# Two GpSimd norms moved three steps, 16-bit one-hot rows for one expert, and w2's first quarter loaded behind the stores and a table

## The chip, the core and the metric

The kernel runs on one core of a Trainium2 chip. The metric is the device time of one execution, in microseconds. Five engines work side by side and meet at semaphores: TensorE (PE, matrix products), the vector engine (DVE), ScalarE (ACT), GpSimd (POOL) and SyncE (SP), which issues most of the DMA transfers. Each engine takes its own instructions in the order in which the program gives them.

## The reference

x is 8 x 256 tokens of 512 channels. First comes a gated recurrence along the sequence (`wkv`), then a mixture of four experts in which each expert takes its 512 best tokens:

```python
x = x + tanh(g_xattn) * wkv(time_decay, time_first, layernorm(x), ctx)
n = layernorm(x).reshape(2048, 512)
logits = n @ Wg + bg
top_vals, top_idx = top_k(logits, 2)          # the other two experts get probability 0
probs = softmax(logits kept only at top_idx)
out = 0
for i in range(4):
    score = where(expert i is in top_idx, probs[:, i], -inf)
    sel_p, sel_idx = top_k(score, 512)        # ties: the earlier token
    p = where(isfinite(sel_p), sel_p, 0)
    h = gelu(n[sel_idx] @ W1[i])              # 512 -> 2048
    out = out.at[sel_idx].add(h @ W2[i] * p)  # 2048 -> 512
x = x + tanh(g_ffn) * out
```

## The kernel before

**Stage A, the recurrence (about 0 to 88 us).** The 2048 tokens are 16 tiles of 128, `t` 0 to 15, in five groups of 2, 4, 4, 4 and 2 tiles. A unit or step `u` is one group times one of four channel blocks, 20 steps in all. In each step TensorE transposes rows, DVE scans and adds, ScalarE does logarithms and exponentials, and POOL multiplies (`quotient`, L1231; `m_rows`, L1222). The residual rows x1 come back from PSUM through ScalarE (`take_rows`, `sum_squares`), which also sums their squares. The second layernorm's rows, xn2, are made by `norm2(t)` on POOL (L1259) for tiles 0 to 9, at the steps that the table `NORMS2` gives (tiles 8 and 9 behind the last step), and by `last_norm2(t)` on ScalarE (L1145) for tiles 10 to 15.

**SP's queue** is one program in order: a wait, an issue, the next wait. For each group it stores x1 (`store_x1`, L548) into the result and xn2 (`store_xn2`, L557) into a table in device memory, from which tokens are gathered later. `first_w2(k, ...)` (L564) loads a quarter, 1 MB, of expert 0's w2 into `rows`, over x1 tiles that are already stored. The order is: x1 and xn2 of groups 0 to 2; the first quarter; x1 of groups 3 and 4; xn2 of groups 3 and 4; the second and third quarter; a wait for gathered tokens; the fourth quarter.

**Stage B, lists (about 88 to 112 us).** DVE finds expert 0's threshold in six rounds, makes flags and prefix sums (with small TensorE products), and so gets for each token its place in the list: `posi`, split into `slot_b` (place modulo 128) and `slot_a` (place divided by 128). `slots(e)` makes `put` (values at their slot) and two halves of `hot`, the one-hot rows (L1786): for each token a row of 128 numbers that is 1 at its place. TensorE multiplies `hot` by `put` (L762) into the list, DVE copies it out (`take_list`), and POOL gathers the listed tokens with four indirect transfers (`gather`, L1300).

**Start of expert 0 (about 101 to 130 us).** ScalarE's order around the change is: `last_norm2` for six tiles (L1145), a copy, `w2_magnitudes(0, (0,))` (L1106; the sum of magnitudes of w2's first quarter, behind a wait for its landing), `w1_high(0)` (L1085; four pieces of the high half of w1), `w2_magnitudes(0, (1,))`, a copy, then `tok_hi` (L1165) with the third and fourth quarters' magnitudes between. TensorE's order is: the list product (L762), a count for the other experts' threshold (L745), a wait for all four pieces of `w1_high`, four warming matmuls (L780), another count, four more warming matmuls, the transposes of the gathered tokens (L797), expert 0's first products (`first_group`, L805; `first_up`, L842), and then its second product and the other experts (L877, L862, L890).

**Memory.** `arena` is reused: in stage A the decay rows lie in its words 4096 to 8191, later the low half of w2. `hot` lies at its end.

The lines of ScalarE's order that the prediction's steps turn on:

```python
w2_magnitudes(0, (0,))
w1_high(0)
w2_magnitudes(0, (1,))
act.wait_ge(g_lanes, 1)
```

Of the kernel before, what the change touches and what calls it, by code (L numbers as in the profile page):

```python
# [19 lines left out]
P = 128  # L20
BATCH, SEQ, D = 8, 256, 512
# [3 lines left out]
TT = N // P  # L25
CT = D // P
HT = H // P
# [29 lines left out]
BF16 = mybir.dt.bfloat16  # L57
I32 = mybir.dt.int32
U32 = mybir.dt.uint32
RMAX = bass.bass_isa.ReduceOp.max  # L60
# [6 lines left out]
EXACT0 = 3  # L67
C_ALL = C_NEXT0 + EXACT0
S_TD, S_GATE, S_WG, S_BG = 0, 2 * CT, 2 * CT + 2, 2 * CT + 2 + CT * E
S_ALL = S_BG + E  # L70
# [40 lines left out]
SCALES2 = {7: 0, 13: 1, 17: 2}  # L111
NORMS2 = {8: (0,), 9: (1,), 14: (2,), 15: (3,), 16: (4,), 17: (5,), 18: (6,), 19: (7,)}
SUMS = (11, 14, 15)
# [15 lines left out]
def constant_table():  # L129
    t = np.zeros((P, C_ALL), np.float32)  # L130
    t[:, C_ID:C_ID + P] = np.eye(P)
    t[:, C_TRI:C_TRI + P] = np.triu(np.ones((P, P)), 1)
    t[:, C_GRP:C_GRP + P] = np.kron(np.ones((Q, Q)), np.kron(np.eye(E), np.ones((LANES, LANES))))
    t[:, C_ONE:C_ONE + LANES] = np.tile(np.eye(LANES), (P // LANES, 1))
    t[:, C_IOTA:C_IOTA + P] = np.arange(P)
    t[:, C_TOK:C_TOK + TT] = np.arange(TT)[None] * P + np.arange(P)[:, None]
    t[:, C_RESET:C_RESET + 2 * E * TT] = (np.arange(2 * E * TT) % TT != 0)
    lane = np.arange(P, dtype=np.int32)[:, None] % LANES
    t[:, C_LANE:C_ONE0] = np.concatenate([lane << shift(r) for r in range(ROUNDS)], 1).astype(np.int32).view(np.float32)
    t[:, C_ONE0:C_LANE0] = np.tile(np.eye(LANES0), (P // LANES0, 1))  # L140
    lane = np.arange(P, dtype=np.int32)[:, None] % LANES0
    for r in range(EXACT0):
        t[:, C_NEXT0 + r] = (lane[:, 0] << shift0(r + 1)) - ones0(r)
    t[:, C_LANE0:C_NEXT0] = np.concatenate([lane << shift0(r) for r in range(ROUNDS0)], 1).astype(np.int32).view(np.float32)
    return t


def program(nc, x, ctx_in, w1, w2, scalars, consts, out):
# [11 lines left out]
    with stack:  # L160
# [31 lines left out]
        def part(home, at, dims, dt=F32):  # L192
            cols = math.prod(dims)
            words = cols * (2 if dt in (F16, BF16) else 4) // 4
            v = home[:, at[0]:at[0] + words]
            at[0] += words
            v = v if dt == F32 else v.bitcast(dt)
            if len(dims) == 2:
                return v.rearrange("p (a b) -> p a b", a=dims[0])
            if len(dims) == 3:  # L200
                return v.rearrange("p (a b c) -> p a b c", a=dims[0], b=dims[1])
            return v
# [45 lines left out]
        beside = [at[0]]  # L248
        tok_rows_hi = part(arena, [at[0]], (ST, D), F16)
        hot = part(arena, at, (TT, P), F16)  # L250
        assert at[0] <= 24 * 1024
        counted = [beside[0]]
# [47 lines left out]
        pos = sb("pos", [P, 2, E, TT])  # L300
        posi = sb("posi", [P, E, TT], I32)
        slot_a = sb("slot_a", [P, E, TT], I32)
        slot_b = sb("slot_b", [P, E, TT], I32)
# [211 lines left out]
        def _(sp):  # L515
# [11 lines left out]
            sp.dma_start(c_sb[:, a:b, :], rows_of(c_v, a, b)).then_inc(s_c[1], 16)  # L527
            sp.dma_start(cst[:, C_TRI:], consts[:, C_TRI:]).then_inc(s_cst, 16)
            a, b = FIRST[2], FIRST[3]
# [36 lines left out]
            for g in range(NG - 2):  # L566
                store_x1(g)
                store_xn2(g)
            first_w2(0, (0, 1))
            store_x1(NG - 2)  # L570
            store_x1(NG - 1)
            store_xn2(NG - 2)
            store_xn2(NG - 1)
            first_w2(1, (2,))
            first_w2(2, (3,))
# [20 lines left out]
        def _(pe):  # L596
# [162 lines left out]
            for t in range(TT):  # L759
                if t % (TT // 2) == 0:  # L760
                    pe.wait_ge(b_hot, t // (TT // 2) + 1)
                last = nc.tensor.matmul(ps[:, PI, 0:ST * 4], hot[:, t, :], put[:, 0, t, :], start=t == 0, stop=t == TT - 1)  # L762
            last.then_inc(b_hotused, 1)
# [598 lines left out]
        def _(dve):  # L1362
# [290 lines left out]
            for r in range(ROUNDS0):  # L1653
# [29 lines left out]
                if EXACT0 <= r < ROUNDS0 - 1:  # L1683
# [16 lines left out]
                                                flags[:, :, 0, :], ALU.add, ALU.mult))  # L1700
            step(nc.vector.scalar_tensor_tensor(posi[:, 0, :], pos[:, 0, 0, :], FAR, pos[:, 1, 0, :], ALU.add, ALU.add))
            nc.vector.tensor_scalar(slot_b[:, 0, :], posi[:, 0, :], P - 1, None, ALU.bitwise_and).then_inc(b_dve, 1)
            step(nc.vector.tensor_scalar(slot_a[:, 0, :], posi[:, 0, :], 7, None, ALU.logical_shift_right), 2)
            step(nc.vector.tensor_tensor(in_a[:, 0, :, :], slot_a[:, 0, :].unsqueeze(2).to_broadcast([P, TT, ST]),
                                         cst[:, C_IOTA:C_IOTA + ST].unsqueeze(1).to_broadcast([P, TT, ST]), ALU.is_equal))
# [71 lines left out]
            def slots(e):  # L1777
# [6 lines left out]
                for n in range(2):  # L1784
                    half = slice(n * TT // 2, (n + 1) * TT // 2)
                    nc.vector.tensor_tensor(hot[:, half, :],  # L1786
                                            cst[:, C_IOTA:C_IOTA + P].unsqueeze(1).to_broadcast([P, TT // 2, P]),
# [214 lines left out]
```

## Time and profile before

| | us |
|---|---|
| median of 3 runs | 463.74 (463.54 to 463.96) |
| the profiled execution | 463.81 |
| its span, first to last instruction | 461.8 |
| TensorE busy | 412.7 (89% of the span) |
| ScalarE busy | 313.2 (68%) |
| DVE busy | 284.7 (62%) |
| POOL busy | 112.2 (24%) |

The rows further down are read so. In a row of a timeline the first number is the start in us from the span's start, the second how long the instructions of the row took, then engine, line, operation, what is written and read, and how many they are; in brackets stands how long the engine had been idle before and what released it. PE is a matmul, PEld a weight load, SPq an issue in SP's queue. A row of issues has the size of one transfer and the time from its issue to its landing. PEclk in a row of windows is TensorE's granted clock as a share of full speed.

### The profile page before, as it was taken

Reading aid. Unit: us, or ns where it says so; the run is one execution under the profiler, and the core shown is the slowest. Engines: PE = TensorE matmul, PEld = TensorE weight load, DVE = VectorE, ACT = ScalarE, POOL = GpSimd, SP = SyncE. Lnnn points to the kernel's source line nnn. Section 1 sums busy time; section 2 is a strip of 40 time slices with the busy share of each in tenths; the row PEclk is TensorE's granted clock in tenths of the full one; section 3 lists DMA queues with packets and bytes.
Section 4 is the critical chain, followed back from the end, with each engine's and each line's share of the span. In section 5 each row is a group of like instructions: output and inputs, shape, how many; then the busy total and the mean of one; then the engine's idle time right before and its main releaser. Section 6 shows DMA issues by size and latency. Waiting matters only on the chain.

```text
span 461.8 us, 7153 instructions
## 1 busy us (share of the span) xinstructions
PE 412.7 (89%) x2067; PEld 203.9 (44%) x2067; DVE 284.7 (62%) x582; ACT 313.2 (68%) x491; POOL 112.2 (24%) x130
## 2 busy tenths in 40 slices
PE   2589898533999999999999999999999999999992
PEld 1444454211844444444444444444444444444472
DVE  7999899898599966655753192456517445550010
ACT  6799899998588783847778780777879057760000
POOL 0788766603100003620003221100132110001121
PEclk9999999955899999999999999999999999999997
DMA  7975120698401746895003959300195510001212
GB/s 257 367 319 229 45 92 1 251 343 278 153 1 50 315 170 217 164 246 206 0 0 126 350 86 320 120 0 1 46 380 114 73 24 0 0 0 14 33 23 24
DMA packets 36327, 62.80 MB, mean 136 GB/s; under 512 B 14352, under 2 KB 14736, under 8 KB 34256
## 3 DMA queue, kind: packets, MB, share of 16 engines
q1 hardware_dynamic: 32064, 53.32, 33.3%
q0 software_dynamic: 3808, 8.65, 9.4%
q10 hardware_dynamic: 432, 0.54, 0.3%
q8 instruction: 12, 0.20, 0.2%
q14 instruction: 11, 0.09, 0.1%
HBM read 46.78 MB, written 12.58 MB: 129 GB/s over the span
## 4 chain that ended last, share of the span: by engine, by line
PE 76%; DVE 7%; issue 2%; POOL 1%; ACT 1%; DVEq 0%; POOLq 0%
PE ps L877 34%; PE ps L862 27%; PE ps L842 7%; PE ps L805 2%; PE ps L890 2%; DVE arena L1388 1%; DVE arena L1659 1%; PE ps L668 1%; POOL arena L1231 1%; PE ps L625 1%; DVE arena L1419 1%; DVE arena L1786 0%; PE ps L797 0%; PE ps L645 0%; PE ps L614 0%
## 5 line engine op out<-in xcount | busy, mean ns | idle before, releaser
L877 PE MATMUL ps<-arena 128*128 128x512 f16 x720 | 156.5, 379 | 0.0
L862 PE MATMUL ps<-arena,early 128*128 128x512 f16 x576 | 124.8, 379 | 0.0
L877 PEld LDWEIGHTS ps<-arena 128*128 128x128 f16 x720 | 69.9, 98 | 83.6
L862 PEld LDWEIGHTS ps<-arena,early 128*128 x576 | 56.4, 98 | 67.9
L1128 ACT ACTIVATE arena<-ps,up 128x512 f32<-128x512 f32 x64 | 43.8, 684 | 58.2 <-PE ps L862 40.8
L1838 DVE SCALAR_TENSOR_TENSOR arena<-arena,h_down 128x512 f32 x48 | 36.1, 751 | 58.5 <-ACT arena L1131 58.5
L1309 POOL DMA_INDIRECT result<-arena,idx x15 | 27.7, 1847 | 175.3 <-DVE arena L1866 113.8
L1131 ACT ACTIVATE arena<-arena,h_down 128x512 f32 x64 | 46.2, 722 | 8.7 <-ACT arena L1128 0.2
L1817 DVE SCALAR_TENSOR_TENSOR early<-w_raw,down,early 128x2048 f16<-128x2048 f32 x16 | 37.0, 2346 | 18.8 <-ACT early L1085 18.8
L1134 ACT ACTIVATE arena<-rows,down x64 | 45.2, 706 | 0.0
L1866 DVE TENSOR_SCALAR arena<-ps,yscale 128x512 f32<-128x512 f32 x15 | 11.2, 747 | 50.6 <-PE ps L877 39.3
L1085 ACT ACTIVATE early<-w_raw,down 128x2048 f16<-128x2048 f32 x16 | 30.7, 1990 | 13.7 <-DVE down L1592 13.7
L1300 POOL DMA_INDIRECT arena<-xn_table,idx x16 | 16.5, 1034 | 96.2 <-DVE plist L1800 92.6
L1388 DVE TENSOR_TENSOR_SCAN arena<-arena,ps 128x1024 f32<-128x1024 f32 (+1 forms) x20 | 37.1, 1854 | 0.0
L1841 DVE SCALAR_TENSOR_TENSOR arena<-rows,down,arena x48 | 35.8, 745 | 0.2 <-issue 0.2
L1106 ACT ACTIVATE arena<-rows 128x2048 bf16<-128x2048 f32 x16 | 30.4, 1900 | 1.6 <-issue 1.6
L842 PE MATMUL ps<-arena,early 128*128 128x512 f16 x144 | 31.4, 379 | 0.0
L614 PE MATMUL ps<-cst,early 128*128 128x128 f32 x64 | 13.0, 318 | 13.4 <-ACT early L951 8.2
L1093 ACT ACTIVATE arena<-w_raw 128x2048 bf16<-128x2048 f32 x12 | 22.8, 1898 | 2.9 <-DVE arena L1848 1.8
L1231 POOL TENSOR_TENSOR arena<-arena 128x512 f32<-128x512 f32 (+1 forms) x19 | 20.4, 1074 | 11.3 <-ACT arena L1016 10.8
L842 PEld LDWEIGHTS ps<-arena,early 128*128 128x128 f16 x144 | 13.7, 98 | 16.7 <-DVE early L1817 0.4
L614 PEld LDWEIGHTS ps<-cst,early 128*128 128x128 f32 x64 | 7.6, 154 | 26.2 <-issue 17.1
(238 smaller groups left out, 479.9 us busy)
## 6 DMA issues: line engine op xcount, KB each, us to landing
w_raw<-in_L_ffn_W SPq DMA_DIRECT2D x4, 4096.0 KB, 14.1
rows<-in_L_ffn_W SPq DMA_DIRECT2D x3, 4096.0 KB, 17.6
rows<-in_L_ffn_W SPq DMA_DIRECT2D x4, 1024.0 KB, 9.2
result<-rows SPq DMA_DIRECT2D x3, 1024.0 KB, 8.6
early<-in_ctx SPq DMA_DIRECT2D x2, 1024.0 KB, 6.5
rows<-in_x SPq DMA_DIRECT2D x2, 1024.0 KB, 11.6
xn_table<-arena SPq DMA_DIRECT2D x4, 512.0 KB, 5.7
xn_table<-arena SPq DMA_DIRECT2D x2, 1024.0 KB, 5.2
```

Source lines behind the costliest of these rows:

```text
L842: last = nc.tensor.matmul(ps[:, PH[q], :], w[:, k, b * P:(b + 1) * P], t[:, k, :], start=n == 0, stop=n == 3 * CT - 1)
L862: last = nc.tensor.matmul(ps[:, PH[q], :], w[:, k, at], t[:, k, :], start=n == 0, stop=n == 3 * CT - 1)
L877: last = nc.tensor.matmul(ps[:, PY[s % 2], :], h[:, t, s * P:(s + 1) * P], w[:, t, :], start=t == 0 and n == 0, stop=t == HT - 1 and n == 2)
L1085: nc.scalar.activation(w1_hi[:, k, :], w1_raw[:, k, :], ACT.Copy, scale=down[:, 0:1]).then_inc(c_w1hi, 1)
L1106: nc.scalar.activation(spent[:, k % 2, :], some, ACT.Abs, scale=1.0 / (HT * D // CT), accum_out=wmax[:, 1, k:k + 1]).then_inc(c_w2sum, 1)
L1128: nc.scalar.activation(h_f[:, q, :], ps[:, PH[q], :], ACT.Gelu, scale=up[:, 0:1]).then_inc(c_gelu, 1)
L1131: nc.scalar.activation(h_hi[:, bass.ds(at, 1), :].rearrange("p a d -> p (a d)"), h_f[:, q, :], ACT.Copy, scale=h_down[:, 0:1]).then_inc(c_ ...
L1134: nc.scalar.activation(w2_hi[:, bass.ds(at, 1), :].rearrange("p a d -> p (a d)"), w2_raw[:, bass.ds(at, 1), :].rearrange("p a d -> p (a d) ...
L1388: nc.vector.tensor_tensor_scan(state[:, u % 2, 1:size + 1], decay[:, u % CT, 0:size], pair(u, 0, size), 0.0, ALU.mult, ALU.add).then_inc(s ...
L1817: nc.vector.scalar_tensor_tensor(w1_lo[:, :, some], w1_raw[:, :, some], down[:, 0:1], w1_hi[:, :, some], ALU.mult, ALU.subtract).then_inc( ...
L1838: nc.vector.scalar_tensor_tensor(row(h_lo), h_f[:, q, :], h_down[:, 0:1], row(h_hi), ALU.mult, ALU.subtract).then_inc(c_hlo, 1)
L1841: nc.vector.scalar_tensor_tensor(row(w2_lo), row(w2_raw), down[:, 1:2], row(w2_hi), ALU.mult, ALU.subtract).then_inc(c_w2lo, 1)
```

## The change

1. `NORMS2`: the norms of tiles 0 and 1 go from steps 8 and 9 to steps 11 and 12 of POOL's order.
2. Expert 0's place numbers are 16-bit integers (`posi_0`, `slot_a0`, `slot_b0`) instead of 32-bit. Its one-hot rows `hot_0` lie with the token index innermost, and are made by comparing `slot_b0` with a table `slot_numbers` of 16-bit integers instead of comparing `slot_b` with a row of float numbers. TensorE reads `hot_0[:, :, t]`, with a step of 16 elements, instead of `hot[:, t, :]`. The other experts stay as they were.
3. The table, 4 KB on each of 128 partitions, is new in the constants. SP loads it into arena words 4096 to 5119, behind the last xn2 store and a wait for the last scan. DVE waits for it (`s_id` at 32) before expert 0's one-hot rows.
4. w2's first quarter is issued behind that table instead of ahead of the x1 stores of groups 3 and 4. ScalarE's order is not touched.

```diff
-NORMS2 = {8: (0,), 9: (1,), 14: (2,), 15: (3,), 16: (4,), 17: (5,), 18: (6,), 19: (7,)}
+NORMS2 = {11: (0,), 12: (1,), 14: (2,), 15: (3,), 16: (4,), 17: (5,), 18: (6,), 19: (7,)}
...
+    slots = np.ascontiguousarray(np.broadcast_to(np.repeat(np.arange(P, dtype=np.int16), TT)[None], (P, P * TT)))
+    return np.ascontiguousarray(np.concatenate([t, slots.view(np.float32)], 1))
...
+        hot_0 = part(arena, [at[0]], (P, TT), F16)
         hot = part(arena, at, (TT, P), F16)
+        slot_numbers = part(arena, [HT * D // 2], (P, TT), I16)
...
-            first_w2(0, (0, 1))
             store_x1(NG - 2)
             store_x1(NG - 1)
             store_xn2(NG - 2)
             store_xn2(NG - 1)
+            sp.wait_ge(s_scan, UNITS)
+            sp.dma_start(arena[:, HT * D // 2:HT * D // 2 + C_SLOTS], consts[:, C_ALL:]).then_inc(s_id, 16)
+            first_w2(0, (0, 1))
             first_w2(1, (2,))
...
-                last = nc.tensor.matmul(ps[:, PI, 0:ST * 4], hot[:, t, :], put[:, 0, t, :], start=t == 0, stop=t == TT - 1)
+                last = nc.tensor.matmul(ps[:, PI, 0:ST * 4], hot_0[:, :, t], put[:, 0, t, :], start=t == 0, stop=t == TT - 1)
...
+                    if isinstance(e, int) and e == 0:
+                        dve.wait_ge(s_id, 32)
+                        nc.vector.tensor_tensor(hot_0[:, :, half], slot_numbers[:, :, half],
+                                                slot_b0[:, half].unsqueeze(1).to_broadcast([P, P, TT // 2]),
+                                                ALU.is_equal).then_inc(b_hot, 1)
+                        continue
```

## Rows read from the trace of the kernel before

**Rows 1.** The page: shares of the span in the chain that ended last.

```profile
PE 76%; DVE 7%; issue 2%; POOL 1%; ACT 1%; DVEq 0%; POOLq 0%
```

**Rows 2.** The chain in order of time: start us, us, what.

```profile
108.15 2.28 DVE arena L1786 x2
...
112.51 0.20 PE ps L745
...
118.59 1.91 PE ps L805 x16
```

**Rows 3.** Timeline, ScalarE, 96 to 119 us.

```profile
96.66 4.34 ACT L1145 ACTIVATE arena<-rows,nb,r_all 128x512 f32<-128x512 f32 x6
...
101.41 1.91 ACT L1106 ACTIVATE arena<-rows 128x2048 bf16<-128x2048 f32 x1
...
104.77 7.68 ACT L1085 ACTIVATE early<-w_raw,down 128x2048 f16<-128x2048 f32 x4 [1.36 <-DVE down L1592]
...
117.86 1.07 ACT L1165 CAST arena<-ps 128x512 f16<-128x512 f32 x2 [3.02 <-PE ps L797]
```

**Rows 4.** Timeline, TensorE, 112 to 115 us.

```profile
112.55 1.87 PE L780 MATMUL ps<-early 128*128 128x512 f16 x4
114.63 0.19 PE L745 MATMUL ps<-g_spot_t,group 128*128 128x8 f16 x1 [0.21 <-DVE g_spot_t L1732]
```

**Rows 5.** Timeline, SP's issues, 89 to 102 us, by short windows.

```profile
89.38 1.53 SPq L564 DMA_DIRECT2D rows<-in_L_ffn_W  x1
90.95 1.92 SPq L548 DMA_DIRECT2D result<-rows  x1
...
99.67 0.37 SPq L557 DMA_DIRECT2D xn_table<-arena  x1
101.07 0.37 SPq L557 DMA_DIRECT2D xn_table<-arena  x1
```

**Rows 6.** Issues, by short windows: tiles, queue, count, KB each, us to landing.

```profile
rows<-in_L_ffn_W SPq DMA_DIRECT2D x1, 1024.0 KB, 9.6
...
result<-rows SPq DMA_DIRECT2D x1, 512.0 KB, 10.0
...
xn_table<-arena SPq DMA_DIRECT2D x1, 1024.0 KB, 5.9
...
xn_table<-arena SPq DMA_DIRECT2D x1, 512.0 KB, 5.7
...
rows<-in_L_ffn_W SPq DMA_DIRECT2D x2, 1024.0 KB, 9.4
...
rows<-in_L_ffn_W SPq DMA_DIRECT2D x1, 1024.0 KB, 5.4
...
result<-rows SPq DMA_DIRECT2D x1, 1024.0 KB, 4.2
```

**Rows 7.** Windows: engines busy (instructions), PEclk, DMA share, and last GB/s.

```profile
96.00:104.00 8.00, 2.25 (x9) 1.24 (x9) 7.44 (x40) 7.40 (x10) 0.00 (x0) 0.50 1.03 394
104.00:106.50 2.50, 0.42 (x3) 0.24 (x3) 2.18 (x15) 1.73 (x1) 0.00 (x0) 0.50 0.94 238
```

**Rows 8.** Timeline, DVE and TensorE's weight loads, 107 to 110 us.

```profile
107.72 0.42 DVE L1779 TENSOR_TENSOR put<-in_a,vals 128x256 f16<-128x256 f16 x1
...
108.07 2.35 DVE L1786 TENSOR_TENSOR arena<-cst,slot_b 128x1024 f16<-128x1024 f32 x2
109.34 0.29 PEld L762 LDWEIGHTS ps<-put,arena 128*128 128x128 f16 x8 [3.25 <-DVE arena L1786]
```

**Rows 9.** Timeline, POOL, 51 to 69 us.

```profile
51.19 0.78 POOL L1259 TENSOR_SCALAR arena<-rows,neg,r_all 128x512 f32<-128x512 f32 x1
...
63.37 1.28 POOL L1231 TENSOR_TENSOR arena<-arena 128x512 f32<-128x512 f32 x1 [1.05 <-ACT arena L1016]
...
66.96 1.27 POOL L1231 TENSOR_TENSOR arena<-arena 128x512 f32<-128x512 f32 x1 [1.08 <-ACT arena L1016]
```

**Rows 10.** Window 50 to 90 us: us, then PE, PEld, DVE, ACT, POOL busy.

```profile
50.00:90.00 40.00, 33.46 (x175) 17.82 (x174) 36.55 (x59) 38.73 (x103) 27.74 (x34) 1.00 0.25 91
```

More of the change, by code:

```diff
@@ L58 @@
 I32 = mybir.dt.int32
+I16 = mybir.dt.int16
 U32 = mybir.dt.uint32
@@ L68 @@
 C_ALL = C_NEXT0 + EXACT0
+C_SLOTS = P * TT // 2
 S_TD, S_GATE, S_WG, S_BG = 0, 2 * CT, 2 * CT + 2, 2 * CT + 2 + CT * E
@@ L144, in constant_table @@
     t[:, C_LANE0:C_NEXT0] = np.concatenate([lane << shift0(r) for r in range(ROUNDS0)], 1).astype(np.int32).view(np.float32)
-    return t
+    slots = np.ascontiguousarray(np.broadcast_to(np.repeat(np.arange(P, dtype=np.int16), TT)[None], (P, P * TT)))
+    return np.ascontiguousarray(np.concatenate([t, slots.view(np.float32)], 1))
 def program(nc, x, ctx_in, w1, w2, scalars, consts, out):
@@ L193, in part @@
             cols = math.prod(dims)
-            words = cols * (2 if dt in (F16, BF16) else 4) // 4
+            words = cols * (2 if dt in (F16, BF16, I16) else 4) // 4
             v = home[:, at[0]:at[0] + words]
@@ L301, in program @@
         posi = sb("posi", [P, E, TT], I32)
+        posi_0 = sb("posi_0", [P, TT], I16)
+        slot_a0 = sb("slot_a0", [P, TT], I16)
+        slot_b0 = sb("slot_b0", [P, TT], I16)
         slot_a = sb("slot_a", [P, E, TT], I32)
@@ L527, in _ @@
             sp.dma_start(c_sb[:, a:b, :], rows_of(c_v, a, b)).then_inc(s_c[1], 16)
-            sp.dma_start(cst[:, C_TRI:], consts[:, C_TRI:]).then_inc(s_cst, 16)
+            sp.dma_start(cst[:, C_TRI:], consts[:, C_TRI:C_ALL]).then_inc(s_cst, 16)
             a, b = FIRST[2], FIRST[3]
@@ L1700, in _ @@
                                                 flags[:, :, 0, :], ALU.add, ALU.mult))
[L1701 to L1704, printed above, removed]
+            step(nc.vector.scalar_tensor_tensor(posi_0[:, :], pos[:, 0, 0, :], FAR, pos[:, 1, 0, :], ALU.add, ALU.add))
+            nc.vector.tensor_scalar(slot_b0[:, :], posi_0[:, :], P - 1, None, ALU.bitwise_and).then_inc(b_dve, 1)
+            step(nc.vector.tensor_scalar(slot_a0[:, :], posi_0[:, :], 7, None, ALU.logical_shift_right), 2)
+            step(nc.vector.tensor_tensor(in_a[:, 0, :, :], slot_a0[:, :].unsqueeze(2).to_broadcast([P, TT, ST]),
                                          cst[:, C_IOTA:C_IOTA + ST].unsqueeze(1).to_broadcast([P, TT, ST]), ALU.is_equal))
@@ L1996 @@
     arrays["in_constants"] = constant_table()
-    args.append(nc.dram_tensor("in_constants", (P, C_ALL), F32, kind="ExternalInput").ap())
+    args.append(nc.dram_tensor("in_constants", (P, C_ALL + C_SLOTS), F32, kind="ExternalInput").ap())
     args.append(nc.dram_tensor("result", (BATCH, SEQ, D), F32, kind="ExternalOutput").ap())
```

## The prediction

> **What bounds the kernel now.** I read four views, in this order. First the page's shares of the chain that ended last: 76% is TensorE [rows 1], so what counts is when TensorE's long unbroken run starts. Then the chain in order of time [rows 2]: it goes through the vector engine's one-hot rows (108.15 us), a small TensorE count (112.51) and expert 0's first product (118.59), and from there to the end it is TensorE without a gap worth naming. Whatever moves the point 118.59 moves the end by as much; nothing before it matters unless it moves that point.
>
> Third, each engine's own sequence just before that point, since a chain shows one releaser only. TensorE starts its warming matmuls at 112.55 [rows 4]. In the code they stand behind a wait for all four pieces of w1_hi, and ScalarE finishes these at 104.77 + 7.68 = 112.45 [rows 3]. So two things arrive together: the list work that the chain names (112.51) and ScalarE's w1_hi, which the chain does not name, 0.1 us before it. ScalarE's order is the point of the case: six last norms, a copy, **the magnitudes of w2's first quarter (L1106, at 101.41)**, then w1_hi (L1085), the second quarter's magnitudes, a copy, tok_hi. It did not wait for the first quarter, because that had landed by 89.38 + 9.6 = 99.0 [rows 5, 6] (rows 6 are, in order: the first quarter; x1 of tiles 14 and 15; xn2 of 10 to 13; xn2 of 14 and 15; the second and third quarter; the fourth; and x1 of tiles 2 to 5, which went alone at 64.6); w1_hi itself waited 1.36 us for its scale. Fourth, the SP queue and its transfers: from 96 to 104 us the DMA engines are full at 394 GB/s [rows 5, 7].
>
> **The change part by part.** Base of the sum: the profiled execution, 463.81 us, of which 461.8 is span; it stands 0.07 above the median 463.74, so differences carry over as they are.
>
> *First quarter of w2 behind the stores and the table.* ScalarE's code is not touched: the magnitudes of the first quarter still stand ahead of w1_hi, on an engine that takes its work in order. So the quarter's landing now decides when w1_hi starts, if it lands later than 104.77 - 1.9 = 102.9 (1.9 is that instruction's own time [rows 3]). Its issue comes behind the last two stores of xn2, which wait for ScalarE's norms, 96.66 to 101.0, and are issued at 99.67 and 101.07 [rows 3, 5]. So the quarter is issued at about 102, where three transfers are ahead of it in SP's queue. I work out the landing from rows:
> 1. The store of tiles 10 to 13 took 5.9 us in a full queue, and a store of the same size took 4.2 us in an empty one [rows 6]. In the kernel before, the x1 store ahead of it landed at about 92.9 + 10.0 = 102.9 (it is issued where the one at 90.95 ends [rows 5]); with the 1 MB quarter gone from ahead of it (2.6 us at 394 GB/s [rows 7]) that becomes 100.3, so the queue is nearly empty and the store lands at 99.67 + 4.2 = 103.9.
> 2. Behind it come 0.5 MB (tiles 14, 15), 0.5 MB (the table) and 1 MB (the quarter), 2.1 million bytes: 5.3 us at 394 GB/s, that is 109.2. Around the end of the stores the rate was 238 GB/s for 2.5 us [rows 7], which loses 1.0 us against 394: 110.2. I take 109.8, a little to the late side, since stores stand ahead here too.
> 3. w1_hi ends at 109.8 + 1.9 + 7.68 = 119.4 instead of 112.45: **+6.9 us**. TensorE's second list count waited 0.21 us for the vector engine between the two groups of warming matmuls [rows 4]; that wait goes, since the vector engine is long done. Net **+6.7 us**.
>
> Bounds of the landing: 102.0 + 5.4 = 107.4 if it goes as the fourth quarter did (5.4 [rows 6]), which gives +4.3; and 111.8 if the last store lands as late as now (101.07 + 5.7 = 106.8), the 1.57 million bytes behind it move at 394 GB/s (4.0) and 1.0 us is lost, which gives +8.7. Later quarters cost nothing: the second is needed at 119.4 and lands some 2.7 us behind the first; the fourth waits for gathered tokens, as now.
>
> Does the wait get absorbed later? Behind w1_hi ScalarE did the second quarter and the copy and then waited 3.02 us for TensorE's transposes [rows 3], which stand behind two groups of warming matmuls; all of that keeps its distance from w1_hi and moves with it. From 118.59 TensorE had no gap to give back. I count none.
>
> *16-bit one-hot rows.* Two comparisons of 1024 elements take 2.35 us [rows 8]. No row shows a 16-bit integer comparison. The nearest with 16-bit data on all sides is the product put, 256 elements in 0.42 us [rows 8], no faster for each element. So the gain lies between nothing and about half, 1.1 us; the four small steps before it keep their count and size. The strided weight loads can cost more than the present 0.29 us for eight [rows 8]. Every part of this lies under the 6.7 us for which TensorE now waits on w1_hi, so I cost it at nothing; without that cover it would be worth up to -1.1. The Trainium skill says (VectorE: DVE Perf Modes, Mode 2×_1P) that a two-tensor operation on 16-bit data with step 1 handles two elements a cycle, which speaks for the full 1.1; by that rule the sum is the same as long as the quarter is late.
>
> *The table and its wait.* The table is 512 KB on SP's queue ahead of the quarter; its time is in step 2. The vector engine now waits for it before the one-hot rows; behind that wait stand the list, the counts, and so the gathers on POOL and TensorE's list product. It lands at about 103.9 + 2.7 = 106.6, with the slow stretch 107.6; the vector engine gets there at 107.72 + 0.42 = 108.1 [rows 8]. Even 5 us late it would lie under the wait for w1_hi. The constants' other load keeps its bytes.
>
> *Two norms three steps later.* norm2 of tile 0, 0.78 us, leaves 51.19, ahead of step 9's quotient, and goes behind step 11's scales, into the 1.05 us in which POOL waited for ScalarE (63.37); tile 1 goes into the 1.08 us before 66.96, so neither makes a quotient late [rows 9]. What is freed cannot reach the end: ScalarE was busy 38.73 of the 40 us from 50 to 90 [rows 10], with gaps of some 0.03 us between dependent instructions, and its sequence leads to the router and the list. I take 0 of 0.78; -0.8 is the bound. The moved norms' store (512 KB, was at 55.22) now goes at about 67 and holds the x1 store behind it on SP by some 2 us; the queue is empty there and nobody needs either before 84.
>
> **Sum:** 6.9 - 0.2 + 0 + 0 = +6.7; 463.74 + 6.7 = **470.4 us**.
>
> **The rivals.**
> - *The quarter isn't held by the queue.* It would land as fast as the lone 1 MB store, 102.0 + 4.2 = 106.2, giving w1_hi at 115.8, +3.1 net: 466.8. For it: the queue is nearly empty by 100. Against it: the second and third quarters, issued right behind the same stores, took 9.4 us on average [rows 6], and two more transfers of 0.5 MB stand ahead. The Trainium skill (DMA: Bandwidth & Descriptors, Anatomy of one DMA) gives a fixed 2.0 us plus bytes at 436 GB/s for one DMA of the GpSimd path; worked out for 1 MB that is an estimate of 4.4 us, which is this rival's time; the 9.4 us speak against it here. Chance 0.07.
> - *The queue is slower than I think.* If the whole 1.57 million bytes behind the last store (106.8) went at the 238 GB/s of the slow stretch, the quarter would land at 113.4 and the end be +10.3: 474.0. Chance 0.04.
> - *Faster: the list is what TensorE waits for, and the quarter is in time.* Place: the two comparisons; price: up to 1.1 us from halving them, of which 0.1 is had while w1_hi ends at 112.45 and more only if w1_hi also comes earlier, as it would by the 0.8 us of the norms. That gives 463.74 - 0.9 = 462.8. It decides from the point that the quarter lands before 102.9. The last store ahead of it is issued at 101.07, so 1 MB would have to be issued and to land within 1.8 us, where the quickest took 4.2; or the whole stage before would have to end 7 us earlier, with only 0.8 to be had. Chance 0.03, a third of which for a draw.
>
> **How the numbers follow.** Forecast 0.86, rivals 0.07, 0.04 and 0.03. A measurement of this kernel can tell about 0.2% (0.9 us) from no change. Faster 0.02, same 0.01, slower 0.97. The range takes the bounds of the landing, +4.1 to +8.7: 467.8 to 472.4; it leaves out the slow queue and most of the unheld quarter, and some of the forecast's own spread.
>
> **What would show it.** Right: ScalarE's first L1106 no longer at 101.41 but near 110, after some 8 us of idle; L1085 starting near 111.7; TensorE's warming matmuls near 119.5 instead of 112.55; the first product near 125.3; and the same unbroken TensorE run to the end. The table's landing comes before 108, and step 9's quotient starts 0.7 earlier on POOL while ScalarE's norms at 96.66 stay where they are. Wrong: L1106 starting before 106 (queue), w1_hi starting without a wait for the first quarter, or ScalarE's norms more than 1 us earlier (the norms' gain does reach the list).

## The result and the profile after

The kernel after takes 470.76 us (median of 4 runs, 470.44 to 470.99), the kernel before beside it on the same chip 463.85: the ratio is 1.0144, 95% interval [1.0125, 1.0162]. The profiled execution took 470.79 us, 468.8 of it span, against 461.8 before.

The chain of the page, the line that answers to [rows 1]:

```profile
PE 73%; ACT 7%; issue 3%; DVE 2%; DMA 2%; POOL 1%; SPq 1%; DVEq 0%; POOLq 0%; ACTq 0%
```

ScalarE has gone from 1% to 7% and DMA has come in with 2%. Where they sit is shown by the chain in order of time (start us, us, what), the kernel after:

```profile
103.67 9.25 DMA rows<-in_L_ffn_W
...
112.92 1.36 ACT early L1095
...
120.55 1.89 PE ps L790 x4
...
125.87 1.91 PE ps L815 x16
```

The one-hot rows and the list, which [rows 2] showed at 108.15 and 112.51, are gone from it. In their place stand w2's first quarter, ScalarE's w1_hi (L1095, L1085 before) and the warming matmuls (L790, L780 before), which now begin only when w1_hi is done.

The engines' own sequences, the timeline of the kernel after (start us, us, engine, line, operation; in brackets the idle time before and its releaser). ScalarE:

```profile
96.33 4.34 ACT L1155 ACTIVATE arena<-rows,nb,r_all 128x512 f32<-128x512 f32 x6
...
110.92 1.91 ACT L1116 ACTIVATE arena<-rows 128x2048 bf16<-128x2048 f32 x1 [9.75 <-DMA rows<-in_L_ffn_W]
...
112.83 7.66 ACT L1095 ACTIVATE early<-w_raw,down 128x2048 f16<-128x2048 f32 x4
...
125.14 1.07 ACT L1175 CAST arena<-ps 128x512 f16<-128x512 f32 x2 [2.29 <-PE ps L807]
```

Against [rows 3] the norms start within 0.33 us of where they did, the first quarter's magnitudes 9.5 us later, behind 9.75 us of idle time, and w1_hi 8.06 us later, no longer waiting for its scale. TensorE:

```profile
108.68 1.27 PE L772 MATMUL ps<-put,arena 128*128 128x16 f16 x16 [2.84 <-DVE arena L1798]
...
120.55 1.89 PE L790 MATMUL ps<-early 128*128 128x512 f16 x4 [8.76 <-ACT early L1095]
122.23 0.21 PE L755 MATMUL ps<-g_spot_t,group 128*128 128x8 f16 x1
122.30 1.87 PE L790 MATMUL ps<-early 128*128 128x512 f16 x4
123.96 1.36 PE L807 MATMUL ps<-cst,arena 128*128 128x128 f32 x8
125.87 1.91 PE L815 MATMUL ps<-arena,early 128*128 128x256 f16 x16 [0.55 <-ACT arena L1175]
```

The wait of 8.76 us stands where the engine waited for nothing worth naming [rows 4]; the 0.21 us ahead of the second count are gone. The first product is 7.28 us later than in [rows 2], the span 7.0 us longer.

The queue. SP's issues by timeline, the kernel after:

```profile
101.16 1.22 SPq L582 DMA_DIRECT2D arena<-in_constants  x1
...
102.47 1.15 SPq L572 DMA_DIRECT2D rows<-in_L_ffn_W  x1
```

and the issues of those stretches (tiles, queue, count, KB each, us to landing), in order the last xn2 store, the table, the first quarter:

```profile
xn_table<-arena SPq DMA_DIRECT2D x1, 512.0 KB, 4.9
arena<-in_constants SPq DMA_DIRECT2D x1, 512.0 KB, 6.7
...
rows<-in_L_ffn_W SPq DMA_DIRECT2D x1, 1024.0 KB, 8.3
```

The last store, issued at 100.74, landed at 105.6; the table at 107.9; the quarter at 102.47 + 8.3 = 110.8.

### The profile page after: what moved, and what is told of

The parts are those of the page before. It is cut to its first block, busy times and chain, and to the rows that moved or that the text cites. A ratio compares the mean times of both kernels' runs of the same rounds, so it can differ in the third digit from the quotient of the medians.

```text
span 468.8 us, 7154 instructions
## 1 busy us (share of the span) xinstructions
PE 413.3 (88%) x2067; PEld 204.4 (44%) x2067; DVE 283.8 (61%) x582; ACT 312.9 (67%) x491; POOL 112.2 (24%) x130
## 4 chain that ended last, share of the span: by engine, by line
PE 73%; ACT 7%; issue 3%; DVE 2%; DMA 2%; POOL 1%; SPq 1%; DVEq 0%; POOLq 0%; ACTq 0%
PE ps L887 33%; PE ps L872 27%; PE ps L852 7%; PE ps L815 2%; PE ps L900 2%; DMA rows<-in_L_ffn_W 2%; ACT early L1095 2%; DVE arena L1398 1%; ACT arena L1052 1%; ACT rows L988 1%; ACT arena L1155 1%; PE ps L790 1%; ACT arena L1023 1%; POOL arena L1241 1%; ACT square L995 0%
## 5 line engine op out<-in xcount | busy, mean ns | idle before, releaser
L887 PEld LDWEIGHTS ps<-arena 128*128 128x128 f16 x720 | 69.9, 98 | 83.6
L1095 ACT ACTIVATE early<-w_raw,down 128x2048 f16<-128x2048 f32 x16 | 30.7, 1989 | 12.4 <-DVE down L1602 12.4
L852 PE MATMUL ps<-arena,early 128*128 128x512 f16 x144 | 31.4, 379 | 0.0
L852 PEld LDWEIGHTS ps<-arena,early 128*128 128x128 f16 x144 | 13.7, 98 | 16.7 <-DVE early L1833 0.4
```

What stands on the lines that cost most here:

```text
L852: last = nc.tensor.matmul(ps[:, PH[q], :], w[:, k, b * P:(b + 1) * P], t[:, k, :], start=n == 0, stop=n == 3 * CT - 1)
L887: last = nc.tensor.matmul(ps[:, PY[s % 2], :], h[:, t, s * P:(s + 1) * P], w[:, t, :], start=t == 0 and n == 0, stop=t == HT - 1 and n == 2)
L1095: nc.scalar.activation(w1_hi[:, k, :], w1_raw[:, k, :], ACT.Copy, scale=down[:, 0:1]).then_inc(c_w1hi, 1)
```

## The experiments

Lines in the experiments' traces differ by a few from those of the kernel they start from. Where a landing is given, it is the start of the issue plus the time to landing. All times are medians, each with the ratio to the kernel before beside it.

### Which of the edits costs the time

**The kernel after, with the quarter back in its old place.**

```diff
+            first_w2(0, (0, 1))
             store_x1(NG - 2)
...
-            first_w2(0, (0, 1))
             first_w2(1, (2,))
```

> The changed kernel with one thing undone: w2's first quarter is issued at its old place, ahead of the x1 stores of groups 3 and 4; the table stays behind the last xn2 store. Theory (ScalarE's wait for the quarter is the whole loss): ScalarE's L1116 runs without a wait near 101, w1_hi starts near 104.4 on its scale, and the time falls from 470.8 to between 463.2 and 464.0. Rival (the table, the vector engine's wait for it, or the strided weight loads cost it): the time stays above 468. If the table lands later than the 107.9 of the changed kernel, the one-hot rows wait for it here, up to 1.5 us, and the time could end near 464.5.

Measured 463.04 us, 0.9987 [0.9977, 0.9996]. The place of the quarter is the whole loss; the rest of the change is a small gain, 0.8 us by the medians and 0.6 by the ratio (0.2 to 1.1). TensorE's timeline in this kernel:

```profile
112.31 1.89 PE L790 MATMUL ps<-early 128*128 128x512 f16 x4 [0.60 <-ACT early L1095]
...
117.16 1.91 PE L815 MATMUL ps<-arena,early 128*128 128x256 f16 x16 [0.55 <-ACT arena L1175]
...
126.33 0.32 PE L729 MATMUL ps<-cst,wtop 128*128 128x128 f32 x1 [1.13 <-DVE wtop L1826]
...
130.06 1.25 PE L852 MATMUL ps<-arena,early 128*128 128x512 f16 x5
```

The first product comes 1.43 us before that of [rows 2], but L852 at 130.06 stands where its counterpart (L842) stood in the kernel before, at 130.15. In between lies a wait of 1.13 us for `wtop`, the scale of w2, which needs the magnitudes of all four quarters. ScalarE took the fourth at 124.08, when it had landed (issued at 117.3, 6.7 us). So most of the gain at the first product was swallowed by the next late thing; in this one profiled execution the span is 0.3 us shorter than before.

**The kernel before, with the quarter alone moved**, behind the last xn2 store; no table, no 16-bit rows, no moved norms.

```diff
-            first_w2(0, (0, 1))
             store_x1(NG - 2)
...
             store_xn2(NG - 1)
+            first_w2(0, (0, 1))
```

> The kernel before with one thing done: the first quarter goes behind the last xn2 store; no table, old one-hot rows, old norms. Theory: the quarter lands about 3.4 us behind the last store (as the second quarter did in the kernel before), at about 109, w1_hi ends near 118.6, and the time is between 467.5 and 469.5, so most of the 7 us; the rest of the 7 is the table ahead of the quarter. Rival (the list side costs it): the time stays within 0.5 us of 463.8.

Measured 471.15 us, 1.0154 [1.0135, 1.0172]. The move alone costs the whole loss, and here the expectation missed: without the table's 512 KB ahead of it the quarter landed no earlier (101.52 + 9.6 = 111.1). ScalarE's timeline:

```profile
111.29 1.91 ACT L1106 ACTIVATE arena<-rows 128x2048 bf16<-128x2048 f32 x1 [9.80 <-DMA rows<-in_L_ffn_W]
```

**The kernel after, quarter ahead of the table.**

```diff
+            first_w2(0, (0, 1))
             sp.wait_ge(s_scan, UNITS)
             sp.dma_start(arena[...], consts[:, C_ALL:]).then_inc(s_id, 16)
-            first_w2(0, (0, 1))
```

> The changed kernel with the table and the quarter exchanged in SP's queue. Theory: the quarter lands about 2 us earlier, near 109, the table some 3 us later, near 111, so the list is 3 us later but lies under ScalarE's wait: the time falls by about 2 us to between 468.3 and 469.5. Rival (the list and the gathers behind the table set the start of TensorE's run): the time rises by about 3 us, to 473 or more.

Measured 470.65 us, 1.0150 [1.0129, 1.0170]: no 2 us earlier, as I had expected, and no later either. TensorE's timeline:

```profile
112.77 1.27 PE L772 MATMUL ps<-put,arena 128*128 128x16 f16 x16 [6.61 <-DVE arena L1798]
...
120.48 1.89 PE L790 MATMUL ps<-early 128*128 128x512 f16 x4 [4.60 <-ACT early L1095]
```

The table landed at 112.0, so the list product came 4.1 us later than in the kernel after, and the warming matmuls at the same time: a list 4 us late is covered by the wait for w1_hi. The quarter landed at 110.7, within 0.1 us of where it landed behind the table.

This kernel has the norms moved, the one above has not, and that settles the norms. POOL's quotient of step 11, the quarter moved alone:

```profile
59.40 1.28 POOL L1231 TENSOR_TENSOR arena<-arena 128x512 f32<-128x512 f32 x1 [2.99 <-ACT arena L1016]
```

and with the norms moved too:

```profile
59.40 1.28 POOL L1241 TENSOR_TENSOR arena<-arena 128x512 f32<-128x512 f32 x1 [3.31 <-ACT arena L1026]
```

The same 59.40, only with a longer wait for ScalarE ahead of it. ScalarE's last norms begin at 96.64 in the one and 96.63 in the other.

### Why the quarter lands at 111 whatever the table does

**The quarter alone, next quarter held** until the first has landed (a rival: the loads behind it take its bandwidth).

```diff
             first_w2(0, (0, 1))
+            sp.wait_ge(s_w2q[0], 16)
             first_w2(1, (2,))
```

> The kernel before with the first quarter behind the last xn2 store (as in the run with the quarter alone, where it landed at 111.1), and SP now waits for its landing before it issues the second quarter. Theory (transfers of one queue run into one another, so that the later quarters take bandwidth from the first): the first quarter lands near 109 and the time falls by about 2 us to 468.5 to 469.7. Rival (only the slow stretch between the stores and the first load holds it): it still lands between 110.5 and 111.5 and the time stays between 470.5 and 471.7.

Measured 470.76 us, 1.0155 [1.0138, 1.0172]; landing 101.74 + 9.3 = 111.0, where the rival of the expectation had it. The loads behind it are not what holds the quarter. With them gone the windows (stretch, its length, then five engines' busy time, PEclk, DMA share, GB/s) show the quarter's own end:

```profile
108.00:109.00 1.00, 0.00 (x0) 0.00 (x0) 1.00 (x2) 0.00 (x0) 0.80 (x1) 0.50 0.54 199
109.00:110.00 1.00, 0.39 (x8) 0.29 (x8) 1.00 (x2) 0.00 (x0) 0.00 (x0) 0.50 0.43 152
110.00:111.00 1.00, 0.26 (x8) 0.26 (x8) 0.69 (x1) 0.00 (x0) 0.00 (x0) 0.50 0.59 174
```

In these last three us the 16 DMA engines are busy about half of the time. Not all of that is the quarter: split by queue, 109 to 111 us (queue, packets, MB, share of the 16 engines), most is a gather of GpSimd on q0, and SP's queue q1, with the quarter, has next to nothing left to move:

```profile
q0 software_dynamic: 72, 0.25, 41.2%
q1 hardware_dynamic: 39, 0.07, 9.8%
```

It looks as if the transfer waited for the last of its parts while the others were done. The gather is not what holds it in general: in the kernel after, and in those with the quarter alone or issued late, q0 moves nothing before 111 us, and the quarter lands at the same time. The Trainium skill (DMA: Bandwidth & Descriptors, Queues, rings and completion order) says that one copy is split over up to 16 rings, each worked through in its own order; a landing set by the slowest ring agrees with a share of 9.8%, but no view here shows single rings.

**The quarter alone, issued only when the last store has landed.**

```diff
+            sp.wait_ge(s_xn2st[NG - 1], 16 * len(runs(FIRST[NG - 1], FIRST[NG])))
             first_w2(0, (0, 1))
```

> The kernel before with the first quarter behind the last xn2 store, and SP now waits for that store's landing (near 106.0) before it issues the quarter, so that no load is in flight while the stores end. Theory (loads in flight beside the ending stores make the slow stretch at 104 to 107 us): the stretch goes, the quarter lands about 4.5 to 5.5 us after its issue, at 110.5 to 111.5, no later than without the wait although it is issued 4.5 us later, and the time stays at 470.5 to 471.7. Rival (queue order alone counts and the stretch is of the stores' own making): it lands 2 us or more later and the time is above 472.5.

Measured 471.52 us, 1.0171 [1.0154, 1.0188]. Issued at 105.59, 4 us later, the quarter landed at 110.9, at the same time as in the others and as expected. So the 4 us in which it stood queued behind the stores bought it nothing. The expectation's reason was not borne out: the slow stretch did not go, an empty one took its place. The windows of this kernel:

```profile
105.00:106.00 1.00, 0.04 (x2) 0.07 (x2) 0.86 (x8) 0.00 (x0) 0.10 (x1) 0.50 0.00 0
106.00:107.00 1.00, 0.17 (x2) 0.06 (x2) 0.86 (x5) 0.00 (x0) 0.17 (x1) 0.50 0.15 47
107.00:108.00 1.00, 0.00 (x0) 0.00 (x0) 0.90 (x5) 0.00 (x0) 1.00 (x1) 0.50 0.60 221
108.00:109.00 1.00, 0.00 (x0) 0.00 (x0) 1.00 (x2) 0.00 (x0) 0.22 (x1) 0.50 1.06 412
```

Two us pass from the issue until anything like the full rate flows.

**The last two xn2 stores cut to a sixteenth**, in the kernel after and in the one with the quarter alone moved. The other channels of these rows are filled with older rows; the edit of the first pair:

```diff
+                if g == 1:
+                    sp.dma_start(xn2_v[:, 10:14, :], x_sb[:, 2:6, :]).then_inc(s_fill, 16)
+                    sp.dma_start(xn2_v[:, 14:16, :], x_sb[:, 4:6, :]).then_inc(s_fill, 16)
+                    sp.wait_ge(s_fill, 32)
+                cols = D if g < NG - 2 else D // 16
                 for i, j in runs(a, b):
-                    sp.dma_start(xn2_v[:, i:j, :], xn2[...]).then_inc(s_xn2st[g], 16)
+                    sp.dma_start(xn2_v[:, i:j, 0:cols], xn2[..., 0:cols]).then_inc(s_xn2st[g], 16)
```

> The kernel after, with the last two xn2 stores (tiles 10 to 15) cut to 32 of 512 channels, so 64 and 32 KB for each issue instead of 1 MB and 0.5 MB; the other channels of these rows in the gather table are filled at about 67 us from older rows, so this kernel leaves out the true second norm of those tokens. Table, quarter and every wait stay. Theory (the ending stores are what the loads behind them lose their time to): the quarter, issued at 102.5 as now, has only the 0.5 MB table ahead and lands at the latest as the fourth quarter did, 5.4 us after its issue, at 107.2 to 107.9 instead of 110.8; time 467.2 to 468.2. Rival (a transfer issued here lands at 111 whatever stands ahead, as in the four kernels so far): landing 110.5 to 111, time 470.8.

> The kernel before with the first quarter alone behind the last xn2 store, no table, and the last two xn2 stores cut to 32 of 512 channels in the same way (the true second norm of tiles 10 to 15 is left out). Theory (ending stores): nothing of size is ahead of the quarter, issued at 101.5; it lands 4.2 to 5.4 us later, at 105.7 to 106.9 instead of 111.1, w1_hi ends at 115.3 to 116.5; with 0.7 us given back behind it as in the kernel after, time 466.0 to 467.2. Rival: landing about 111, time 471.2.

Measured 470.20 us, 1.0129 [1.0108, 1.0149], and 469.15 us, 1.0112 [1.0095, 1.0129]; landings 110.8 and 108.8. Neither tells the theories apart: the fill was issued at 83.6 us, not at 67 as the text above has it, its wait held back the stores of 83 to 93 us, and the engines were full with those until 103. So the cut stores' place was taken by others, and the last of all stores landed at 104.8 and 104.7. What the windows do show is the same dip behind the end of those stores, in the second kernel:

```profile
103.00:104.00 1.00, 0.83 (x4) 0.43 (x3) 0.90 (x5) 0.00 (x0) 0.00 (x0) 0.50 1.21 237
104.00:105.00 1.00, 0.21 (x1) 0.10 (x1) 0.86 (x7) 0.00 (x0) 0.03 (x1) 0.50 0.72 74
```

**The same pair, with the fill behind the first xn2 store**, where the queue stands idle, so that no other store moves.

```diff
+                if g == NG - 2:
+                    sp.wait_ge(s_fill, 48)
+                cols = D if g < NG - 2 else D // 16
...
+                if g == 0:
+                    for i in (10, 12, 14):
+                        sp.dma_start(xn2_v[:, i:i + 2, :], x_sb[:, 0:2, :]).then_inc(s_fill, 16)
```

> As the kernel e11 (the kernel after with the last two xn2 stores cut to 64 and 32 KB; the true second norm of tiles 10 to 15 is left out), but the older rows are filled into the table behind the first xn2 store, at about 67 us, where the queue stands idle until 83 us, so that no x1 store is moved. In e11 the fill held the stores of 83 to 93 us back by 3 to 6 us, and the DMA engines were busy with them until 103, so it did not test the theory. Theory (stores that end just ahead of the loads cost them time): from 97 us the queue is empty, the 0.5 MB table and the quarter start into it at 101.5 and 102.5; the quarter lands at 106.5 to 107.9, the time is 466.7 to 468.2. Rival (about 111 whatever stands ahead): 470.8.

> As the kernel e12 (the kernel before with the quarter alone behind the last xn2 store, the last two xn2 stores cut to 64 and 32 KB; the true second norm of tiles 10 to 15 is left out), with the fill behind the first xn2 store, where the queue is idle. Theory (ending stores): the quarter, issued at about 101.5, goes into an empty queue and lands 4.2 to 5.4 us later, at 105.7 to 106.9; time 465.5 to 467.0. Rival (about 111 whatever stands ahead): 471.2.

Measured 469.16 us, 1.0109 [1.0092, 1.0127], and 467.15 us, 1.0070 [1.0054, 1.0087]. The rival (111 whatever stands ahead) is out: the quarter landed at 109.1 and 107.6. Both landings are later than the theory said, by 1.2 and 0.7 us against its late end. Issues of the second kernel, the last store and the quarter:

```profile
xn_table<-arena SPq DMA_DIRECT2D x1, 32.0 KB, 1.5
...
rows<-in_L_ffn_W SPq DMA_DIRECT2D x1, 1024.0 KB, 5.5
```

and its windows:

```profile
102.00:103.00 1.00, 0.00 (x0) 0.00 (x0) 0.93 (x4) 0.04 (x1) 0.00 (x0) 0.50 0.21 33
103.00:104.00 1.00, 0.85 (x5) 0.74 (x5) 0.88 (x8) 0.00 (x0) 0.10 (x1) 0.50 0.34 86
104.00:105.00 1.00, 0.29 (x2) 0.00 (x0) 0.95 (x4) 0.00 (x0) 0.60 (x1) 0.50 1.00 326
```

The 33 GB/s of the first us are not the quarter. All packets that start in it are small, those of the 32 KB store:

```profile
DMA packets 272, 0.03 MB, mean 33 GB/s; under 512 B 272, under 2 KB 272, under 8 KB 272
```

So 1 MB, issued at 102.06 into a queue that is empty but for that store, takes 5.5 us: it moves nothing in the first us, 86 GB/s in the second, 326 in the third. Put together ("late fill" is the pair whose older rows were written at 83.6 us):

| kernel | ahead of the quarter | quarter issued | store ahead landed | quarter landed |
|---|---|---|---|---|
| after | stores, table | 102.47 | 105.6 | 110.8 |
| quarter alone | stores | 101.52 | 106.0 | 111.1 |
| quarter, then table | stores | 101.50 | 106.0 | 110.7 |
| next quarter held | stores | 101.74 | 106.2 | 111.0 |
| stores waited for | none in the queue | 105.59 | 105.6 | 110.9 |
| small stores, late fill, table | other stores, table | 102.81 | 104.8 | 110.8 |
| small stores, late fill, alone | other stores | 101.76 | 104.7 | 108.8 |
| small stores, table | table | 102.10 | 102.6 | 109.1 |
| small stores, alone | nothing | 102.06 | 103.1 | 107.6 |

In the first five the quarter lands 4.7 to 5.3 us after the last store, nearly what it takes alone in an empty queue (5.3 to 5.5): standing in the queue hid hardly any of its start. The 1.5 MB of stores cost it 3.5 us where it goes alone (111.1 against 107.6). This is no exact rule. With the late fill the quarter alone landed 4.1 us after the last store, and in the kernel before the second quarter, queued behind the same stores, landed 3.4 us after the last of them (101.49 + 8.7 = 110.2 against 106.8). The table ahead costs 1.5 us in the empty queue, 2.0 with the late fill, and nothing behind the full stores. That the table moves in the time that the quarter's start would take anyway would explain the nothing, but that is argued, not shown, and why it costs 2.0 us behind the other stores stays open. Each landing is that of one profiled execution, and the four times of a kernel lie up to 1.6 us apart, so differences of less than about 1 us between single landings tell little.

### What stands behind the wait

**The kernel after, w1_hi ahead of the quarter's magnitudes** on ScalarE: the quarter stays late, and nothing waits for it.

```diff
-            w2_magnitudes(0, (0,))
             w1_high(0)
+            w2_magnitudes(0, (0,))
             w2_magnitudes(0, (1,))
```

> The changed kernel with ScalarE's order turned: w1_high(0) ahead of the magnitudes of w2's first quarter; SP's order, table and list as changed. Theory: nothing that TensorE needs stands behind the quarter any more, w1_hi runs from 104.4 to 112.1, the warming starts there, and the time is between 462.9 and 463.9 although the quarter still lands near 111. Rival (the late w2 loads crowd the gathers' transfers or hold the list): the time stays above 466. A second way to lose: both magnitudes behind w1_hi fill ScalarE's 3.0 us of idle before tok_hi, up to +0.5.

Measured 466.31 us, 1.0061 [1.0039, 1.0082]: 4.5 us of the loss are back, but 2.5 us above the kernel before remain. It is the rival of the expectation that came out. TensorE's timeline:

```profile
112.56 1.89 PE L790 MATMUL ps<-early 128*128 128x512 f16 x4 [0.58 <-ACT early L1095]
...
117.65 2.23 PE L807 MATMUL ps<-cst,arena 128*128 128x128 f32 x8 [1.47 <-DMA arena<-xn_table,idx]
120.22 2.41 PE L815 MATMUL ps<-arena,early 128*128 128x256 f16 x16 [0.34 <-ACT arena L1175]
```

The warming matmuls start as before, but the transposes now wait 1.47 us for gathered tokens. The issues of that stretch:

```profile
arena<-xn_table,idx POOLq DMA_INDIRECT x4, 5.9
```

The four gathers took 3.7 us each (median) in the kernel before and 5.9 here. From 112 to 118 us the DMA engines moved 391 GB/s here and 160 in the kernel before. There the gathers had them to themselves (0.93 of 0.96 MB); here 1.44 MB on SP's queue, the later quarters of w2, go beside 0.91 MB of gathers. And TensorE, idle for 1.47 us behind its warming, got a higher clock only at about 121 us (the 0.86 is PEclk; it was 0.50 in the us before):

```profile
121.00:122.00 1.00, 1.00 (x10) 0.84 (x8) 0.40 (x1) 1.00 (x1) 0.00 (x0) 0.86 0.72 238
```

So transposes and first product took 2.23 and 2.41 us instead of 1.77 and 1.91.

**Can the 1.43 us that the first experiment gained early be kept?** The kernel with the quarter back, the fourth quarter released one gathered tile sooner:

```diff
-            sp.wait_ge(c_tok[SPT], 16)
+            sp.wait_ge(c_tok[SPT - 1], 16)
             first_w2(3, (4,))
```

> The changed kernel with the first quarter at its old place, and the fourth quarter released by the second gathered tile instead of the third. With the quarter back, TensorE waited 1.13 us (before L729) for the fourth quarter's magnitudes. Theory: this wait is what held the 1.4 us gained at the first product; the fourth quarter lands about 1.3 us sooner, the wait goes, and the time is near 462.0 (461.6 to 462.5), against 463.0 with the quarter back. Rival: the earlier load crowds the third and fourth gathers, which then make the transposes late, and the time is 463 or more.

Measured 463.22 us, 0.9991 [0.9982, 1.0001]. Again the rival: issued at 116.2 instead of 117.3, the quarter took 7.6 us instead of 6.7 and landed 0.2 us sooner. It now shares the engines with the last gather, and the time is as it was. The wait for `wtop` did shrink to 0.39 us, but only because the products ahead of it started 0.56 us later. That the fourth quarter caps the gain fits these rows; no run takes the cap away, so it is argued.

**The same, with the warming matmuls released by the first piece of w1_hi** instead of all four:

```diff
-                pe.wait_ge(c_w1hi, START + CT)
+                pe.wait_ge(c_w1hi, START + 1)
...
+                pe.wait_ge(c_w1hi, START + CT)      # ahead of the first product
```

> As the run before (quarter at its old place, fourth quarter released by the second gathered tile), and TensorE's warming waits for the first piece of w1_hi alone; the first products wait for all four. With the quarter back, TensorE waited 0.60 us for w1_hi before the warming. Theory: the warming starts at 111.6 and the first product about 0.6 us sooner, so the time is near 461.5, if the gathered tiles have landed by then (the second landed near 116.4). Rival: the gathers hold the transposes, and the time is that of the run before, within 0.3 us.

Measured 463.23 us, 0.9995 [0.9985, 1.0004]. The warming began at 112.32, as without it, since the list had become what it waits for: the one-hot rows began at 108.60, after 0.38 us of waiting for the table. Once the warming no longer waits for all of w1_hi, the table's landing is on the path to it.

## Why the prediction was right

The forecast of 470.4 us named the mechanism, the place and the sign, and was 0.4 us short of the 470.76 measured. The mechanism is shown: the quarter alone moved gives the whole loss, and the quarter moved back takes it away. That the number came so close is in part luck, since a landing that was set too early and a give-back that was set too small cancel. The terms, one by one:

**The landing** (steps 1 and 2) was the term that counts, and was 1.0 us early: 109.8 forecast, 110.8 measured. Step 1 was right: the store of tiles 10 to 13 landed at 99.34 + 4.3 = 103.6 against 103.9. Its premise was even safer than it said: the x1 store ahead landed at 90.61 + 7.8 = 98.4, not 100.3, and from 97 to 100 us the DMA engines moved 25, 2 and 0 GB/s. Taking the quarter out of its old place left them idle there. Step 2 was the mis-sized one. It counted bytes at 394 GB/s, the table's 1.3 us among them, and lost 1.0 us in a slow stretch. Its own sum was 110.2; the 109.8 that was taken instead is 0.4 of the 1.0 us missed, and no row asked for it. The runs show another make-up: with the full stores the last one lands at 105.6 to 106.2 and the quarter some 5 us behind it, with or without the table. A sum of that kind from the rows would have been 103.9 + 1.3 = 105.2 for the last store, plus the 5.4 us of the fourth quarter [rows 6], 110.6; I had used that 5.4 only from the issue, as the early bound of 107.4. The lower end of the range, +4.1, is 0.2 below that bound's +4.3, a slip on which nothing hangs.

**w1_hi** then followed as told: the magnitudes at 110.92, w1_hi at 112.83 + 7.66 = 120.49, 8.04 us later than [rows 3] against 6.9 forecast; the landing makes 1.0 of the 1.1 us between them.

**What is given back behind it** was set at 0.2 us and is 0.72 by the first product (8.00 at the warming, 7.28 at L815). The 0.21 is there. The larger part, 0.41, is the transposes, 1.36 us instead of 1.77, which I held to keep their distance. TensorE's timeline in the kernel before:

```profile
116.33 1.77 PE L797 MATMUL ps<-cst,arena 128*128 128x128 f32 x8
```

The windows show a higher clock under them, the kernel before:

```profile
112.50:117.50 5.00, 4.79 (x16) 2.31 (x17) 3.39 (x20) 2.33 (x3) 3.50 (x4) 0.50 0.58 161
117.50:118.50 1.00, 0.61 (x4) 0.34 (x2) 0.03 (x1) 0.64 (x2) 0.00 (x0) 0.83 0.73 201
```

and the kernel after:

```profile
120.50:124.50 4.00, 3.95 (x12) 1.83 (x13) 1.61 (x9) 2.35 (x3) 0.37 (x1) 0.50 0.65 244
124.50:126.50 2.00, 1.45 (x13) 1.18 (x12) 0.74 (x2) 1.36 (x3) 0.00 (x0) 0.97 0.00 0
```

TensorE's granted clock (column PEclk; 0.50 is 1.2 GHz, 1.00 is 2.4) was 0.50 up to 117.5 us in the one, when most of the transposes (116.33 to 118.10) were done, and the engine had stood still for 0.21 us in the middle of its warming. In the other, where it had not, the clock was 0.97 from 124.5, under most of the transposes (123.96 to 125.32). That the missing pause is the reason fits both kernels and is not shown by itself. Another 0.28 us less in the span than at the first product lies somewhere in 343 us of TensorE work of two single executions; its cause is open. So w1_hi, 1.1 us later than forecast, and 0.8 us more given back than forecast nearly cancel.

**The 16-bit rows** lay between nothing and -1.1 us and came out at the far end, hidden. DVE's timeline, the kernel after:

```profile
107.39 0.42 DVE L1789 TENSOR_TENSOR put<-in_a,vals 128x256 f16<-128x256 f16 x1
107.93 1.29 DVE L1798 TENSOR_TENSOR arena<-arena,slot_b 128x1024 f16<-128x1024 int16 x2
```

1.29 us against 2.35 [rows 8]: the rule that I cited from the Trainium skill (VectorE: DVE Perf Modes, Mode 2×_1P) agrees, and `put`, which I took as the nearest row, was no measure for it. The suspicion about the strided weight loads came out as well. TensorE's weight loads, the kernel after:

```profile
108.68 1.18 PEld L772 LDWEIGHTS ps<-put,arena 128*128 128x128 f16 x16 [2.94 <-DVE arena L1798]
```

Sixteen loads take 1.18 us, twice eight took 0.58 [rows 8]; the list product itself takes 1.27 us in one piece. The Trainium skill (TensorE: Matmul & The Clock Gate, Weight-path perf modes) lets its fast weight load work with column steps up to 1,024 elements; with a step of 16 the loads here take twice as long all the same. Whether that mode is on in either kernel, no row tells.

**The table** was forecast at 106.6 to 107.6 against a need at 108.1. It landed at 107.9, and the one-hot rows began at 107.93: in time by nothing to spare, and under cover anyway, as the kernel with the table last shows (4.1 us late, no time lost). **The norms** give 0 of 0.78 us, as forecast: 59.40 in both kernels.

**"Later quarters cost nothing"** was right only for this kernel: the gathers beside them took 5.5 us instead of 3.7, and it does not show because everything else is later still. Take the wait for the quarter away and 1.47 us of waiting for gathered tokens stand in the open, with a late clock behind.

**The rivals.** "Not held by the queue" (466.8) is near what the kernel with small stores and no table gives (467.15): a nearly empty queue, a landing 5.5 us behind the issue. With the table ahead it is 469.16, and with the stores there it does not happen. "Faster" was priced at 0.9 us; with the quarter in time the rest of the change gave 0.6 to 0.8, and the rows point to a cap that I had not named, the fourth quarter.

## What to carry to other kernels

A load that an in-order engine waits for belongs ahead of stores that nobody waits for soon; queued behind them, count its landing from the last store's landing plus what such a load takes alone (here 3.4 to 6.0 us behind it, mostly about 5), not from bytes at full rate (2.7 us for 1 MB). A step that costs nothing under a long wait has not been shown to be free: look at what becomes late when the wait is taken away, as here the gathers, and then the clock. And an early gain can be lost to the next landing on the path: here 1.43 us at the first product became 0.8 us or less at the end.

## What the runs showed of the hardware

- A 1 MB load issued into a queue that was empty but for 32 KB moved nothing in its first us and 86 GB/s in the second, and landed after 5.5 us. The Trainium skill (DMA: Bandwidth & Descriptors, Anatomy of one DMA) gives for the GpSimd path 2.0 us fixed, most of it behind the last byte, which for 1 MB is an estimate of 4.4 us; the trace has 5.5 us on SP's queue, and the slow part stands ahead of the data.
- Issuing that load 4 us earlier, behind stores, brought it in no earlier (111.1 and 110.9 us). The slow stretch of [rows 7] lay at the end of the stores, and moved with it: 103 to 105 us (237 and 74 GB/s) in the kernel whose stores end there.
- 16-bit comparisons with a broadcast middle dimension ran at half the time of the float ones, 1.29 against 2.35 us for two of 1024 columns.
- The four indirect gathers took 3.7 us (median) with the DMA engines to themselves, and 5.5 and 5.9 us in the two kernels with 1 MB loads beside them.
